# Inverse norms and softmax denominators copied across partitions by DMA through DRAM in place of selector matmuls

### Which function is being tuned?

```python
x = _rmsnorm(_layernorm(tokens), norm_w)
q = x @ Wq
k, v = jnp.split(x @ Wkv, 2, axis=-1)
...
normed = q / jnp.maximum(norm(q), 1e-12) * ((gamma + 1.0) * 8)     # per head; k likewise
sim = tanh((q @ k.T) / 50) * 50 * 64 ** -0.5
out = softmax(sim) @ v
tokens = tokens + out @ Wo
...
h = gelu(_layernorm(tokens) @ bw1.T + b1)                           # bw = alpha * sign(w)
tokens = tokens + h @ bw2.T + b2
```

### What does the change do?

The selector `spread` and the jobs `nq`, `nk` and `ob` go, and with them the split in bf16 parts. The tile of inverse norms is written to a DRAM tensor by one DMA a group. Two DMAs a pair read the pair's rows back, each row onto 64 partitions, into one of two buffers (512 KB a pair), and one VectorE product over 1024 elements makes the pair's q and k. The reciprocals of the denominators go the same way: four DMAs out, and two loads for each two pairs (512 KB), followed by four products over 1024 elements. All these DMAs are issued by SyncE, in one fixed order with waits. Gamma of q and k is folded into ScalarE's copy of raw q. A slot has six places in place of nine. VectorE, not ScalarE, copies the value product. The Newton iteration for the inverse norm has seven steps and not nine, and the normed input is written over `x_in`.

```diff
-PLACES = 9
-SCORES_AFTER, VALUES_AT = 2, 5
+PLACES = 6
+SCORES_AFTER, VALUES_AT, DENOMINATORS_BEFORE = 0, 3, 5
...
+    [(PREP, "x", 0), (PREP, "qk", 0), (PREP, "qk", 1), (FIN, "pv", 7), (PREP, "v", 0), (PREP, "v", 1)],
+    [(PREP, "qk", 2), (PREP, "qk", 3), (PREP, "qk", 12), (NORM, "pv", 0), (PREP, "v", 2), (PREP, "ss", 0)],
+    [(PREP, "qk", 13), (PREP, "qk", 14), (PREP, "qk", 15), (NORM, "pv", 1), (PREP, "v", 3), (PREP, "ss", 3)],
+    [(PREP, "qk", 4), (PREP, "qk", 5), (FIN, "wo", 0), (NORM, "pv", 2), (PREP, "v", 4), None],
+    [(FIN, "ta", 0), (PREP, "qk", 6), (PREP, "qk", 7), (NORM, "pv", 3), (PREP, "qk", 8), (PREP, "qk", 9)],
+    [(PREP, "ss", 1), (PREP, "qk", 10), (PREP, "qk", 11), (NORM, "pv", 4), (PREP, "ss", 2), (FIN, "t2", 0)],
+    [(PREP, "v", 5), (FIN, "h", 0), (FIN, "h", 1), (NORM, "pv", 5), (FIN, "h", 2), (FIN, "h", 3)],
+    [(PREP, "v", 6), (PREP, "v", 7), None, (NORM, "pv", 6), (FIN, "y", 0), (FIN, "ty", 0)],
...
+    (0, 5): ["den_reciprocal"],
+    (1, 5): ["divide0"],
+    (2, 1): ["divide1", "stats"],
+    (2, 4): ["divide2"],
+    (2, 5): ["divide3"],
...
+UNITS_AT = (0, 0, 0, 0, 0, 0, 0, 5)
-BY_SCALAR = ("qk", "v", "pv")
+BY_SCALAR = ("qk", "v")
...
+            def norms_to_dram(r, parity):
+                sp.wait_ge(rnorm_steps, r * NEWTON_STEPS + NEWTON_STEPS)
+                sp.dma_start(norm_rows[parity], rnorm[:, :]).then_inc(norms_out, 16)
+            def load_norms(g, j, parity):
...
+                    sp.wait_ge(units_ready, g * PAIRS + (j if j == PAIRS - 1 else j - 1))
+                for e in range(2):
+                    row = norm_row(2 * j, e)
+                    rows = norm_rows[0 if isinstance(r, int) and r == 0 else parity, row:row + 33:32, :]
+                    sp.dma_start(norms[j % 2][e * DH:(e + 1) * DH, :, :], rows.partition_broadcast(DH))\
+                        .then_inc(norms_loaded[j % 2], 16)
+            def dens_to_dram(n, parity):
+                sp.wait_ge(rden_ready, n + 1)
+                for e in range(2):
+                    for s in range(2):
+                        c = 32 * (2 * e + s)
+                        sp.dma_start(den_rows[parity, e, :, s, :], rden[c:c + PAIRS, :]).then_inc(dens_out, 16)
+            def load_dens(n, parity, k):
+                if k == 0:
+                    sp.wait_ge(dens_out, n * 64 + 64)
+                if k >= 2:
+                    sp.wait_ge(o_divided, n * 4 + (k - 1))
+                for e in range(2):
+                    rows = den_rows[parity, e, 2 * k:2 * k + 2, :, :]
+                    sp.dma_start(dens[k % 2][e * DH:(e + 1) * DH, :, :, :], rows.partition_broadcast(DH))\
+                        .then_inc(dens_loaded[k % 2], 16)
...
+                load_norms(g, 2, 1 - b)
+                load_norms(g, 3, 1 - b)
...
+                if fin:
+                    dens_to_dram(g - 1, 1 - b)
+                    load_dens(g - 1, 1 - b, 0)
+                    load_dens(g - 1, 1 - b, 1)
+                load_norms(g, 4, 1 - b)
+                if fin:
+                    load_dens(g - 1, 1 - b, 2)
+                    load_dens(g - 1, 1 - b, 3)
+                for j in range(5, PAIRS):
+                    load_norms(g, j, 1 - b)
+                if prep:
+                    norms_to_dram(g + 2, b)
+                    load_norms(g + 1, 0, b)
+                    load_norms(g + 1, 1, b)
...
-                    taken(pe, unit_job(g, "nq", j, prep, fin))
-                    taken(pe, unit_job(g, "nk", j, prep, fin))
+                    pe.wait_ge(units_ready, g * PAIRS + (j + 1))
...
-                    taken(pe, find("ob", PAIRS - 1))
+                    pe.wait_ge(o_divided, group * 4 + 4)
...
+            def unit_vectors(g, j, parity):
+                dve.wait_ge(norms_loaded[j % 2], g * (PAIRS // 2 * 32) + (j // 2 + 1) * 32)
...
+                nc.vector.tensor_tensor(units[j % 2][:, :, :], raw[:, t:t + 2, :], norms[j % 2][:, :, :], ALU.mult)\
+                    .then_inc(units_ready, 1)
+            def divide(n, parity, k):
+                dve.wait_ge(dens_loaded[k % 2], n * 64 + (k // 2 + 1) * 32)
+                place = o_place(2 * k, parity)
+                o = o_sb[:, place:place + 2, :].rearrange("p j (s q) -> p j s q", s=2)
+                nc.vector.tensor_tensor(o, o, dens[k % 2][:, :, :, :], ALU.mult).then_inc(o_divided, 1)
...
+                elif kind == "pv":
+                    last = nc.vector.tensor_copy(o_sb[:, o_place(i, parity), :], bank)
```

More of the change, by code:

```diff
@@ L82 @@
+    (5, 5): ["newton0"],
+    (6, 0): ["newton1", "newton2"],
+    (6, 1): ["newton3"],
+    (6, 2): ["newton4", "newton5"],
+    (6, 4): ["newton6"],
+}
+UNITS_AT = (0, 0, 0, 0, 0, 0, 0, 5)
+LN1_POWER_AT, LN2_POWER_AT, GELU_AFTER = 3, 4, 6
+BY_SCALAR = ("qk", "v")
 QK_FIRST = (0, 1, 2, 3, 4, 5, 6, 7, 12, 13, 14, 15, 8, 9, 10, 11)
@@ L85 @@
          + [("qk", t) for t in QK_FIRST[8:12]] + [("v", 2), ("ss", 3)]
-         + [("qk", t) for t in QK_FIRST[12:16]] + [("nq", 0), ("nk", 0), ("ss", 2)]
-         + [("v", t) for t in range(3, 8)])
-LAST = ([("pv", 7)] + [("ob", j) for j in range(PAIRS)] + [("wo", 0), ("ta", 0), ("t2", 0)]
+         + [("qk", t) for t in QK_FIRST[12:16]] + [("v", 3), ("ss", 2)]
+         + [("v", t) for t in range(4, 8)])
+LAST = ([("pv", 7), ("wo", 0), ("ta", 0), ("t2", 0)]
         + [("h", t) for t in range(HT)] + [("y", 0), ("ty", 0)])
@@ L132 @@
 EARLY_PAIRS = 4
-def early(group, j):
-    return isinstance(group, int) and group == 0 and j < EARLY_PAIRS
 class Job:
@@ L156, in job_of @@
     return Job((AT_1 if prep else AT_1_ENDING).jobs[kind, i], g - 1)
[L159 to L171, removed]
 def last_job(kind, i):
@@ L180, in rank, with norm_round, norm_row, build @@
     return (QK_FIRST if isinstance(group, int) and group == 0 else QK_ORDER).index(t)
-O_TURNS = 3
+O_TURNS = 2
 def o_place(j, parity):
     return j if j >= O_TURNS else j + PAIRS * parity
+RAW_SINGLE = 12
 def raw_place(t, parity):
-    return t if t < 12 else t + 4 * parity
-def build(nc, x, wq, wkv, wo, w1, w2, vectors, sel32, sel16, out):
+    return t if t < RAW_SINGLE else t + 4 * parity
+def norm_round(group, pair):
+    return 0 if isinstance(group, int) and group == 0 and pair < EARLY_PAIRS else group + 1
+def norm_row(t, e):
+    return 32 * (t % 4) + 2 * (t // 4) + e
+def build(nc, x, wq, wkv, wo, w1, w2, vectors, sel32, out):
     f32, f16, bf16, i32 = mybir.dt.float32, mybir.dt.float16, mybir.dt.bfloat16, mybir.dt.int32
@@ L253, in build @@
         o_sb = sb("o_sb", [P, PAIRS + O_TURNS, TOK])
-        rden = newton[:, 0:SEQ]
-        part_d = part_n[:, 0:SEQ]
-        rd3 = sb("rd3", [P, SEQ], bf16)
+        rden = sb("rden", [P, SEQ])
+        dens = [sb(f"dens{b}", [P, 2, KT, SEQ]) for b in range(2)]
         residual = sb("residual", [P, NTT, DIM])
@@ L296, in build @@
         rnorm_steps = sem("rnorm_steps")
-        rnorm_parts = sem("rnorm_parts")
+        norms_out = sem("norms_out")
+        norms_loaded = [sem(f"norms_loaded{b}") for b in range(2)]
+        units_ready = sem("units_ready")
         scores_full = sem("scores_full")
@@ L303, in build @@
         den_done = sem("den_done")
-        rden_parts = sem("rden_parts")
+        rden_ready = sem("rden_ready")
+        dens_out = sem("dens_out")
+        dens_loaded = [sem(f"dens_loaded{b}") for b in range(2)]
+        o_divided = sem("o_divided")
         row_stats2 = sem("row_stats2")
@@ L368, in iteration @@
                 if group_follows(g, 2):
-                    sp.wait_ge(x_normed, g * NTT + 2 * NTT)
+                    taken(sp, job_of(g, "x", 0, prep, fin))
                     load_x(g + 2)
+                load_norms(g, 2, 1 - b)
+                load_norms(g, 3, 1 - b)
+                if isinstance(g, int) and g == 0:
+                    norms_to_dram(1, 1)
+                if fin:
[12 more added lines that the diff above has]
+                    load_norms(g + 1, 1, b)
                 if fin:
@@ L381, in last @@
             def last():
+                dens_to_dram(GROUPS - 1, 1)
+                for k in range(PAIRS // 2):
+                    load_dens(GROUPS - 1, 1, k)
                 taken(sp, last_job("ty", 0))
@@ L491, in take @@
                     copy = nc.scalar.activation(v_sb[parity][:, t, c:c + TOK], bank, ACT.Copy, scale=1.0 / WSCALE)
-                elif kind == "pv":
-                    copy = nc.scalar.activation(o_sb[:, o_place(i, parity), :], bank, ACT.Copy)
                 else:
                     square(job, rank(i, group), group).then_inc(squares_ready, 1)
-                    copy = nc.scalar.activation(raw[:, raw_place(i, parity), :], bank, ACT.Copy)
+                    if i < RAW_SINGLE and not (isinstance(group, int) and group == 0):
+                        act.wait_ge(units_ready, (group - 1) * PAIRS + (i // 2 + 1))
+                    target = raw[:, raw_place(i, parity), :]
+                    if i % 2:
+                        copy = nc.scalar.activation(target, bank, ACT.Copy)
```

(108 more changed lines are left out.)

138 lines of the change are left out of this document (41 added, 97 removed).

### Where does the old version spend its time?

The page is one execution under the profiler, slowest core; times in us unless marked ns, Lnnn a source line. Parts: engine busy times, 40 slices in busy tenths (PEclk is TensorE's granted clock), DMA queues, the critical chain, the costliest instruction groups (busy, mean ns, idle before and its releaser), DMA issues.

```text
span 1406.0 us, 23813 instructions
## 1 busy us (share of the span) xinstructions
PE 1264.7 (90%) x8072; PEld 612.9 (44%) x8072; DVE 759.4 (54%) x1264; ACT 958.4 (68%) x1331; POOL 407.3 (29%) x551
## 2 busy tenths in 40 slices
PE   5899999799998999989899898998999999998965
PEld 1444444444444444444444444444444444444432
DVE  6655563655545465554655547464465655537443
ACT  6788586576865678566785767777676785866540
POOL 0333223232231323223242232322322232222320
PEclk9999999999999999999999999999999999999997
DMA  3000000000000000000000000000000000000000
GB/s 127 16 8 1 1 24 1 24 2 0 24 1 25 1 1 23 1 25 1 1 23 1 24 1 19 6 1 25 0 24 1 1 24 1 16 1 16 1 15 8
DMA packets 28039, 18.17 MB, mean 13 GB/s; under 512 B 1040, under 2 KB 27152, under 8 KB 27792
## 3 DMA queue, kind: packets, MB, share of 16 engines
q1 hardware_dynamic: 26960, 14.68, 3.6%
q10 hardware_dynamic: 960, 1.85, 0.4%
HBM read 12.33 MB, written 4.19 MB: 12 GB/s over the span
## 4 chain that ended last, share of the span: by engine, by line
PE 60%; ACT 15%; DVE 11%; issue 11%; POOL 1%; ACTq 0%; DVEq 0%; DMA 0%; POOLq 0%
PE score L653 14%; PE work L605 11%; PE work L560 8%; PE work L579 7%; PE work L634 4%; ACT squares L478 4%; PE work L590 4%; PE work L597 3%; PE work L584 3%; ACT o_sb L493 3%; ACT raw L496 3%; DVE residual L876 2%; PE den_ps L666 2%; ACT probs L526 2%; ACT probs L521 2%
## 5 line engine op out<-in xcount | busy, mean ns | idle before, releaser
L431 POOL TENSOR_TENSOR key_sums<-probs 128x512 f32<-128x512 f32 x256 | 325.9, 1274 | 909.1 <-ACT probs L526 906.4
L521 ACT ACTIVATE probs<-score 128x1024 f32<-128x1024 f32 x256 | 251.5, 1046 | 139.6 <-PE score L653 139.4
L526 ACT ACTIVATE probs<-probs 128x1024 f32<-128x1024 f32 x256 | 274.6, 1073 | 0.2
L653 PE MATMUL score<-q_unit,k_unit 64*128 64x256 f32 x2048 | 264.2, 399 | 4.4 <-DVE k_unit L841 2.3
L605 PE MATMUL work<-probs,v_sb 128*64 128x256 f32 x2048 | 249.3, 385 | 16.6 <-DVE hid L853 16.0
L478 ACT ACTIVATE squares<-work 128x512 f32<-128x512 f32 x256 | 157.6, 616 | 152.0 <-PE work L579 151.7
L653 PEld LDWEIGHTS score<-q_unit,k_unit 64*128 64x128 f32 x2048 | 194.1, 192 | 69.9 <-issue 50.5
L605 PEld LDWEIGHTS work<-probs,v_sb 128*64 128x64 f32 x2048 | 135.8, 136 | 127.5 <-issue 41.9
L841 DVE SCALAR_TENSOR_TENSOR q_unit<-work,small,raw 128x512 f32<-128x512 f32 x128 | 96.0, 750 | 168.7 <-PE work L597 168.7
L496 ACT ACTIVATE raw<-work 128x512 f32<-128x512 f32 x256 | 159.4, 623 | 0.0
L845 DVE TENSOR_TENSOR o_sb<-o_sb,work 128x512 f32<-128x512 f32 x128 | 83.9, 685 | 82.4 <-PE work L612 82.4
(11 more groups left out here) (97 smaller groups left out, 1297.9 us busy)
## 6 DMA issues: line engine op xcount, KB each, us to landing
x_in<-in_tokens_dram SPq DMA_DIRECT2D x16, 256.0 KB, 3.2
residual<-in_tokens_dram SPq DMA_DIRECT2D x16, 256.0 KB, 2.8
out_dram<-out_sb SPq DMA_DIRECT2D x16, 256.0 KB, 2.3
probs<-in_Wkv_dram SPq DMA_DIRECT2D x2, 512.0 KB, 6.7
spread<-in_sel_dram ACTq DMA_DIRECT2D x1, 1024.0 KB, 11.5
probs<-in_Wq_dram ACTq DMA_DIRECT2D x1, 512.0 KB, 4.6
wo_sb<-in_Wo_dram SPq DMA_DIRECT2D x1, 512.0 KB, 11.7
consts<-in_sel_dram SPq DMA_DIRECT2D x1, 257.0 KB, 4.1
```

The lines of the kernel that those rows point to most:

```text
L431: nc.gpsimd.tensor_tensor(key_sums[b][:, s, :, :], tiles[:, :, 0, :], tiles[:, :, 1, :], ALU.add)\
L521: nc.scalar.activation(probs[j % 2][s][:, :], score[:, s, :], ACT.Tanh, scale=1.0 / SOFTCLAMP).then_inc(scores_taken, 1)
L526: nc.scalar.activation(probs[j % 2][s][:, :], probs[j % 2][s][:, :], ACT.Exp, scale=SOFTCLAMP * DH ** -0.5).then_inc(probs_ready, 1)
L653: mm = nc.tensor.matmul(score[:, s, c:c + SEQ], keys, q_unit[j % 2][own, s * SEQ:(s + 1) * SEQ], start=True, stop=True)
```

### How fast was the old version?

| what | value |
|---|---|
| median of 3 runs | 1409.28 us (1406.48 to 1409.62) |
| profiled execution, its own time | 1407.84 us |
| its span in the trace | 1406.0 us |
| TensorE matmuls busy | 1264.7 us, 90% |
| ScalarE busy | 958.4 us, 68% |
| VectorE busy | 759.4 us, 54% |
| GpSimd busy | 407.3 us, 29% |
| DMA, mean over the span | 13 GB/s, 18.17 MB |
| chain that ended last, by engine | PE 60%, ACT 15%, DVE 11%, issue 11% |
| one group in the middle, 684 to 768 us | 84.00 us: PE 79.10, ACT 61.14, DVE 47.66, POOL 25.38 busy |
| ScalarE, copy of the value product (L493) | 78.3 us in 128 |
| VectorE, products of q and k with the spread norms (L841) | 96.0 and 95.1 us in 128 each |

### What was predicted before the run?

TensorE was taken to set the pace, its matmuls busy 79.1 of 84.0 us in a middle group. The terms summed as 1409 - 97 + 16 + 5 = 1333, say 1332 us, range 1285 to 1380 us.

### Faster or slower?

Change in run time: -4.3%.

| what | before | after |
|---|---|---|
| median | 1408.97 us (4 runs) | 1345.53 us (4 runs) |
| ratio after to before | | 0.957 (95% interval 0.9534 to 0.9607) |
| span of the profiled execution | 1406.0 us | 1342.1 us |
| TensorE matmuls busy | 1264.7 us | 1174.7 us |
| rest of the span | 141.3 us | 167.4 us |

What follows compares the result with a forecast made beforehand.

Steps and rivals of the forecast that it cites:

- Size of the stream: TensorE's matmuls: without the norm and denominator spreads of eight pairs, 6.1 us a group less, 97 us in 16 groups.
- What is given back: ScalarE's fuller slots and VectorE's order return about 1 us a group (16 us); the last group's exposed round trip some 5 us.
- The scores' waits: TensorE's scores no longer wait for spreads multiplied just before them; no size of its own was given.
- ScalarE's relief: ScalarE loses 78.3 us of copies, so the bank comes free earlier after the value product; VectorE takes the copies on.
- VectorE's work about even: VectorE loses 191 us of q and k products and 0.685 us denominator products, gains twelve 1.7 us products a group.
- Round trips mostly hidden: Norm loads have over a slot (about 9 us); denominators' write, load, product take about 8 us, with about a slot.
- The end: In the last group the round trip through DRAM is exposed, costing some 5 us.
- The way to slower that was named: Broadcast loads at the 1024 KB load's pace (11.5 us): 69 us a group, denominators 8 us late, near 1440 us; slower 0.09.

### Why was the prediction right, and where its terms were off?

The main cause of the gain is the shorter stream of TensorE: the spread matmuls (in a group sixteen of 512 columns for the norms and sixteen of 256 columns for the denominators) are no longer in it. TensorE's busy time fell from 1264.7 to 1174.7 us. When matmuls with as many columns were put back into the new kernel, without the waits of the spreads, it took 1418.8 us, against 1345.5 us with the change and 1409 us before: all of the gain went. And with the spreads merely cut to 64 columns in the kernel before, and the value copy moved to VectorE, 55 of the 63 us were there with nine places and nine Newton steps. What the two Newton steps fewer bring by themselves was not tried.

- **Size of the stream.** Forecast was 6.1 us a group and 97 us in all, from the distance of starts in the timeline. Measured are 5.9 us in a middle group and 90 us in all. This term is 7 us of the 13 us by which 1332 us missed 1345.5 us.
- **What is given back.** Forecast were 16 us in the groups and 5 us at the end. Measured are 26 us of additional idle time on TensorE over the whole span, of which 0.95 us in each middle group; the stretch at the end became 5.3 us longer. The size was nearly right; the reason was only half right. The forecast put it down to ScalarE's fuller slots and VectorE's order. ScalarE's slots did not get fuller: two groups took it 119.3 us before and 111.8 us after. It is VectorE's order, mostly in one place: Newton steps for the next group stand between the parts of the hidden layer. TensorE waits there for the banks that VectorE empties between the steps (23.4 us for the value copy, 16.4 us for the hidden layer in some 14 groups), and GELU on ScalarE waits for the last part (111.1 us in the 16 groups), with 10.6 us more on TensorE behind it. With four of the seven steps left out, the new kernel took 1295.5 us. That is 50 us less, more than was given back, so some of it is idle time that the kernel before had too. The steps stood between the same parts before, and cost ScalarE no idle time at GELU in any group but the last, since it had other work (in one group until 4.5 us after the last part).
- **The scores' waits.** The forecast let the scores' waits for products just before them go. Before, these were 2.3 us in all between 100 and 1240 us; after, they are 14.7 us, nearly all at the turn of the loop. There the first product of q and k for the next group stands behind VectorE's last job of the feed-forward part, and TensorE waits 1.55 us a turn for it, with or without the four Newton steps.
- **ScalarE's relief.** The forecast let the bank come free earlier because ScalarE loses 78 us of copies. In the new kernel that brings nothing: with the copy back on ScalarE it took 1347.1 us. In the old order the relief was needed, but not for that bank: in the kernel before, the spreads cut to 64 columns brought 1384.8 us, with the copy moved as well 1353.7 us, and TensorE's waits behind the value copy were 45.8 us and 49.3 us. What fell were its weight loads' waits for ScalarE's copies of raw q and k (35.4 to 15.9 us) and its waits for VectorE's residual (20.6 to 8.9 us). So here a shorter stream paid in full only once the engine right behind it had been relieved. Which part of the new order (six places, the jobs' distribution, products that need no bank) makes the copy's place indifferent was not tried and stays open.
- **VectorE's work about even.** The outcome is right, 759.4 us before and 731.6 us after, but not by the forecast's terms. By these, 192 products of 1.7 us would have taken 326 us in place of the 275 us of products that went, with the copies on top. In fact the long products took 1.37 and 1.46 us, 269 us in all. The copies added 88.3 us, and 77 us of splits into bf16 parts, which the forecast did not count, went: there it had luck. And a busy share of 55% said nothing of the slot of the hidden layer, where VectorE is the chain.
- **Round trips mostly hidden.** Right, though longer than forecast. A broadcast load of 256 KB landed in 4.9 (norms) or 4.5 us (denominators), more than the 2.8 us taken from the residual. The denominators' way, forecast at about 8 us, took 18.8 us from the reciprocal's end to the last product's (675.8 to 694.6 us in one group), with four loads on two buffers, the last of which waited for a product. Still VectorE waited only 11.7 us for norms over the whole run, and 51.7 us for denominators. Of this, 16.8 us reached TensorE as idle time ahead of the output projection. A third buffer for the denominators let the last load start a division earlier and changed nothing (1346.3 us): that load then took 7.2 us and not 4.7 us.
- **The end.** There nothing covers the trip. Forecast were "some 5 us", without a working, and 5.3 us were measured. The chain of waits of the new kernel, after the last pair (start, us, what):

```profile
1294.43 1.76 DVE rden L852
...
1297.20 1.41 DMA den_rows<-rden
...
1300.43 5.00 DMA dens<-den_rows
...
1311.61 1.23 DVE o_sb L877
```

From the reciprocal to the last division it takes 18.4 us, 10.7 us of it transfers (1.41, 5.00 and 4.33 us); the stretch from the last scores to the end grew from 54.0 to 59.3 us. A store of 8 KB took 1.41 us here from its last issue to its release, and a store of 256 KB 2.0 us from issue to landing, so most of a small store's time doesn't come from its bytes. The Trainium skill, "DMA: Bandwidth & Descriptors", section "Anatomy of one DMA — SWDGE (gpsimd) path", puts most of the fixed cost of about 2 us of a DMA issued by GpSimd down to the confirmation that the last byte has landed. These were issued by SyncE, and no run here shows where their time goes.

The way to slower that was named, loads at the pace of the slow 1 MB load, didn't come: the queue moved 120 MB at 34.6% of the engines' span.

### What carries over to other kernels?

Work that only repeats rows across partitions can leave TensorE for DMA where the next use is a whole stage away; here its price showed most plainly at the end of the program, where nothing covers the trip. Before counting on a shorter stream, look at which engine stands right behind it: cutting the spreads to 64 columns in the kernel before brought 23 us with ScalarE close behind, and 55 us once ScalarE had been relieved of the value copies. And when a stretch gets shorter, look for independent work that sits between parts of a result that another engine waits for, because room that hid it may be gone.

### What was not expected of the hardware?

VectorE and GpSimd slow each other. The first guess of the Newton iteration reads and writes on-chip memory alone. It took 0.43 us before, where no GpSimd sum ran at that moment; after, it took 1.07 us on the mean, and 1.16 us where it began inside a pair of GpSimd sums:

```profile
642.94 2.69 POOL L482 TENSOR_TENSOR key_sums<-probs 128x512 f32<-128x512 f32 x2 [5.77 <-ACT probs L582]
643.34 1.16 DVE L824 TENSOR_SCALAR rnorm<-sumsq 128x512 int32<-128x512 int32 x1
```

GpSimd's sums, unchanged, went from 1274 to 1421 ns on the mean, and GpSimd's busy time, with as many instructions, from 407.3 to 482.0 us.

The same shows in the products, by the starts and ends in the traces. The new product of q and k, both of whose factors lie in on-chip memory, took 1.21 us where no GpSimd sum ran in its time (89 of 128), and 2.04 us on the mean where one ran for over 30% of it (19). The products before, which read one factor from a PSUM bank, took 0.74 to 0.75 us either way. So by taking the bank away the change also made the products open to this: an estimate from 1.37 against 1.21 us in 128 products, and 1.46 against 1.22 us in 64, is 36 us of VectorE's busy time. Two of the Newton steps between the parts of the hidden layer took 1.03 us beside a sum, and 0.69 us without.

The Trainium skill, "SBUF — State Buffer", section "SBUF: two separate sides", says that the two engines share a pair of ports as an exclusive lock, for a VectorE operation in a two-port mode or with two inputs in SBUF, and that the loser waits for the whole instruction. The rows fit that, but no run here isolates it, and what it costs the kernel in time stays open.
